# One block for the modulation, the first weights and batch 0's input stage of layer 0

### What does this kernel compute?

```python
x = L0_attn_x                                              # (8, 256, 512)
mod = (_silu(L0_c) @ L0_wmod).reshape(8, 6, 1, -1)         # L0_wmod: (512, 3072)
sa, ca, ga, sb, cb, gb = (mod[:, j] for j in range(6))
ga = (2 * (ga >= 0) - 1) * jnp.maximum(jnp.abs(ga), 0.25)  # gb likewise
h = _layernorm(x, axis=-1) * (1 + ca) + sa
x = x + ga * _L0_attn_ref(h, ...)      # scan over time, 512 features x 16 states
h = _layernorm(x, axis=-1) * (1 + cb) + sb
x = x + gb * _L0_ffn_ref(h, ...)       # Wg, Wu: (1376, 512), Wd: (512, 1376), scales ag, au, ad
...                                    # layer 1: a second modulation, attention, feed-forward

# inside _L0_attn_ref
xp = jnp.einsum('bld,rd->blr', x, x_proj_w)                # 16 + 16 + 16 columns: dt_in, B, C
dt = jax.nn.softplus(jnp.einsum('blr,dr->bld', dt_in, dt_proj_w) + dt_proj_b)
dA = jnp.exp(dt[..., None] * A)
dBx = dt[..., None] * B[:, :, None, :] * x[..., None]
# h_t = dA_t * h_(t-1) + dBx_t;  y_t = sum over states of h_t * C_t
```

### What does the change do?

The block of `prologue` and the input steps of batch 0 become one block inside `layer0`, ahead of `whole_weights`; the pipeline's block then starts with the first scan. `prologue` and `ARRIVALS` are gone, and the modulation's buffers are laid over those of layer 0: three slots for its six pieces (four before), the rows in three groups of partitions. All six modulation pieces are issued before the first piece of `w0`; pieces 3 to 5 wait for the products of pieces 0 to 2. The three pieces of layer 1 are multiplied behind batch 0's projections. The broadcast of batch 0's B and C, and pieces 3 to 8 of `w0`, are issued behind the sixth product, and VectorE's checks all follow the modulation. Batch 0's scale and shift come to `colA` by a copy from PSUM and not through memory, the gate has four instructions (six before), and the constants for layer 1 have a semaphore of their own.

```diff
-ARRIVALS = [("wmod", 0), ("wmod", 1), ("wmod", 2), ("w0", 0), ("w0", 1), ("w0", 2), ("wmod", 3), ("w0", 3),
-            ("wmod", 4), ("w0", 4), ("wmod", 5)] + [("w0", j) for j in range(5, W0N)]
...
-        prologue(nc, io, scr, w0, flag, shared)
-        whole_weights(nc, io, scr, w0, flag)
         front = Front(nc, whole, shared)
         layer0(nc, io, scr, w0, flag, front)
...
         def whole(eng, part):
-            for name, at in inputs:
-                part(name, 0, 0)
             body(None, 0, None, 1, part)
...
+        slots = (place(6, 4), front.shared[:, 0:2 * KT * D], front.shared[:, 2 * KT * D:4 * KT * D])
+        wm = lambda j: slots[j % 3].rearrange("p (k n) -> p k n", k=KT)
+        raw = place(0, 6).rearrange("p (s n) -> p s n", s=3)
...
+        group = lambda r: slice(32 * (r // 2), 32 * (r // 2) + NB)
...
+        with nc.Block() as block:
+            @block.sync
+            def _(sp):
...
+                def wmod(j):
+                    if j >= 3:
+                        sp.wait_ge(rows_ps, j - 2)
...
+                def weights(j):
+                    if j >= 3:
+                        sp.wait_ge(compared, j - 2)
...
+                sp.dma_start(cT, io["cT"]).then_inc(c_in, 16)
+                sp.dma_start(ident[:], io["ident"]).then_inc(c_in, 16)
+                wmod(0)
+                part("stats1", 0, 0)
+                for t, s in ((xpw, "xpw"), (dtw, "dtw"), (vecs, "vecs"), (A, "A_log")):
+                    sp.dma_start(t[:], io[s]).then_inc(const_in.sem, 16)
+                wmod(1)
+                wmod(2)
...
+                for j in range(3, 6):
+                    wmod(j)
+                for j in range(3):
+                    weights(j)
+                for t, s in ((front.cs, "cs"), (mask, "mask"), (front.b12, "b12")):
+                    sp.dma_start(t[:], io[s]).then_inc(late_in.sem, 16)
+                store(0)
+                sp.wait_ge(rows_ps, 6)
+                part("proj", 0, 0)
+                for j in range(3, 6):
+                    weights(j)
+                store(1)
+                for j in range(6, W0N):
+                    weights(j)
+                sp.wait_ge(stored, 16 * 6)
...
+            @block.scalar
+            def _(act):
...
+                part("stats1", 0, 0)
+                part("norm1", 0, 0)
+                for k in range(KT):
+                    act.activation(diagD[:, k], ident[:], ACT.Copy, scale=Dv(k)).then_inc(a_ready.sem, 1)
+                part("features", 0, 0)
+                part("proj", 0, 0)
...
+                part("softplus", 0, 0)
+                part("log", 0, 0)
...
+                for j in range(6):
+                    rounding(j)
...
+                part("first", 0, 0)
...
+                for j in range(6, W0N):
+                    rounding(j)
+
+            @block.vector
+            def _(dve):
...
+                def gate(out, g, q):
+
+                    link(dve.tensor_scalar(r2[q], g, -1.0, None, ALU.mult))
+                    link(dve.scalar_tensor_tensor(r2[q], r2[q], 0.25, g, ALU.max, ALU.max))
+                    link(dve.tensor_scalar(r1[q], g, 0.0, 2.0, ALU.is_ge, ALU.mult))
+                    link(dve.scalar_tensor_tensor(out, r1[q], -1.0, r2[q], ALU.add, ALU.mult))
...
+                modulation(0)
+                dve.wait_ge(cols_ps, 1)
+                dve.tensor_copy(colA[:, 0:2 * KT], pc[:, 0:2 * KT, 0]).then_inc(colA_in.sem, 16)
...
+                modulation(1)
+                modulation(2)
+                by_feature(0)
+                part("log", 0, 0)
+                dve.wait_ge(ln_ready.sem, 1)
+                part("dt", 0, 0)
+                for j in range(3, 6):
+                    modulation(j)
+                by_feature(1)
+                for j in range(W0N):
+                    check(j)
+                dve.wait_ge(compared, W0N)
+                dve.reduce_max(inexact[:, W0N:W0N + 1], inexact[:, 0:W0N], AX.X).then_inc(counted, 1)
+                part("first", 0, 0)
...
+            @block.tensor
+            def _(pe):
...
+                modulate(0)
+                pe.wait_ge(rows_sb, 2)
+                turn(0, 0)
+                modulate(1)
+                part("features", 0, 0)
+                modulate(2)
+                pe.wait_ge(const_in.sem, 64)
+                part("proj", 0, 0)
+                part("z", 0, 0)
+                pe.wait_ge(rows_sb, 6)
+                turn(0, 1)
+                turn(0, 2)
+                for j in range(3, 6):
+                    modulate(j)
...
+                for g in range(3):
+                    turn(1, g)
...
+        whole_weights(nc, io, scr, w0, flag)
+
+        block = ctx.enter_context(nc.Block())
```

More of the change, by code:

```diff
@@ L330, in front_tensor @@
         ins.then_inc(fr.qk_ps.sem, 1)
[L333 to L471, removed]
-            def by_feature(l):
-                dve.wait_ge(cols_ps, l + 1)
-                dve.tensor_copy(cols[:, l].rearrange("p b c -> p c b"), pc[:]).then_inc(cols_sb, 1)
-            dve.memset(inexact[:], 0.0).then_inc(counted, 1)
-            dve.memset(ones[:], 1.0).then_inc(counted, 1)
-            dve.wait_ge(counted, 2)
-            def check(j):
-                dve.wait_ge(rounded, j + 1)
-                src = raw[:, j % 3, 0:w0_len(j)]
-                dve.scalar_tensor_tensor(src, src, 1.0, w0[:, w0_cols(j)].bitcast(F32), ALU.mult,
-                                         ALU.not_equal, accum_out=inexact[:, j:j + 1]).then_inc(compared, 1)
-            for what, j in (("wmod", 0), ("w0", 0), ("wmod", 1), ("w0", 1), ("w0", 2), ("wmod", 2), ("w0", 3),
-                            ("cols", 0), ("w0", 4), ("wmod", 3), ("w0", 5), ("wmod", 4), ("w0", 6), ("wmod", 5),
-                            ("w0", 7), ("cols", 1), ("w0", 8)):
-                {"wmod": modulation, "w0": check, "cols": by_feature}[what](j)
-            dve.wait_ge(compared, W0N)
-            dve.reduce_max(inexact[:, W0N:W0N + 1], inexact[:, 0:W0N], AX.X).then_inc(counted, 1)
-            dve.wait_ge(sum_ps, 1)
-            dve.tensor_copy(flag[:], px[0:1, 0:1]).then_inc(flagged, 1)
@@ L615, in layer0 @@
         x2_ready = S("x2_ready", 1, ahead=1)
-        block = ctx.enter_context(nc.Block())
+        late_in, ln_ready, vec_ready, column_clear = S("late_in", 0), S("ln_ready", 0), S("vec_ready", 0), S("column_clear", 0)
         late = MI - 2
@@ L700, in whole, with sync_steps @@
             body(NB - 1, None, None, None, part)
-        @block.sync
-        def _(sp):
-            for t, s in ((xpw, "xpw"), (dtw, "dtw"), (vecs, "vecs"), (A, "A_log"), (ident, "ident"), (front.cs, "cs"),
-                         (mask, "mask"), (front.b12, "b12")):
-                sp.dma_start(t[:], io[s]).then_inc(const_in.sem, 16)
-            for s in (x2_out, *bc_in):
-                sp.sem_inc(s.sem, s.ahead)
+        def sync_steps(sp):
             def broadcast_bc(b, h):
@@ L723, in part @@
                                  ).then_inc(xa_in.sem, 16)
-                    before(sp, h_ready, b, 1)
-                    sp.dma_start(colA[:], scr["cols"][0, b]).then_inc(colA_in.sem, 16)
+                    if not (isinstance(b, int) and b == 0):
+                        before(sp, h_ready, b, 1)
+                        sp.dma_start(colA[:], scr["cols"][0, b]).then_inc(colA_in.sem, 16)
                 elif step == "proj":
@@ L759, in part, with gpsimd_steps @@
                                  ).then_inc(x2_out.sem, 16)
-            whole(sp, part)
-        @block.gpsimd
-        def _(pool):
-            pool.memset(mhalf[:], -0.5).then_inc(set_up.sem, 1)
-            pool.memset(eps[:], EPS).then_inc(set_up.sem, 1)
-            pool.memset(minus_one[:], -1.0).then_inc(set_up.sem, 1)
-            pool.memset(front.one[:], 1.0).then_inc(set_up.sem, 1)
-            pool.memset(dA[:, :, :, 0:1], 0.0).then_inc(set_up.sem, 1)
-            for j, value in enumerate((1.0, 0.0, 1.0)):
-                pool.memset(front.heads[:, j * HD:(j + 1) * HD], value).then_inc(set_up.sem, 1)
-            pool.wait_ge(set_up.sem, 8)
+            return part
+        def gpsimd_steps(pool):
             def rsqrt(b, j, ve, rs):
@@ L787, in part, with scalar_steps @@
                     front_gpsimd(pool, front, step[6:], b, i)
-            whole(pool, part)
-        @block.scalar
-        def _(act):
-            act.wait_ge(const_in.sem, 128)
-            act.wait_ge(set_up.sem, 8)
-            act.copy(front.identb[:], ident[:])
-            act.copy(front.maskb[:], mask[:])
-            act.activation(ln_one[:], minus_one[:], ACT.Ln, scale=-1.0).then_inc(set_up.sem, 1)
-            act.activation(A[:], A[:], ACT.Exp).then_inc(a_ready.sem, 1)
-            act.wait_ge(a_ready.sem, 1)
-            act.mul(A[:], A[:], -1.0).then_inc(a_ready.sem, 1)
-            for k in range(KT):
-                act.activation(diagD[:, k], ident[:], ACT.Copy, scale=Dv(k)).then_inc(a_ready.sem, 1)
-            act.wait_ge(a_ready.sem, 2 + KT)
```

(226 more changed lines are left out.)

### What does the profiler show before the change?

How to read it: one execution, slowest core, us unless ns; L and a number is a source line. 1 busy time by engine, 2 the same in 40 slices (tenths; PEclk the granted TensorE clock), 3 DMA queues, 4 the chain that set the end, 5 groups by cost and what they waited for, 6 DMA issues and landing times. The chain is left out here.

```text
span 1592.2 us, 23778 instructions
## 1 busy us (share of the span) xinstructions
PE 1340.6 (84%) x9154; PEld 1002.8 (63%) x9154; DVE 1116.7 (70%) x1042; ACT 749.0 (47%) x1547; POOL 216.0 (14%) x230
## 2 busy tenths in 40 slices
PE   5725579898898979898899878999999999999886
PEld 1214467676666767576767555867676767677665
DVE  3619999999999999999984554646454655454532
ACT  2256476656656575654543324343434343434142
POOL 0000010101001010100031111313232322222112
PEclk9856889999999999999999979999999999999898
DMA  9430211221211121121311725151515151515110
GB/s 373 168 141 28 81 59 55 78 76 66 87 66 34 59 93 54 66 87 53 100 54 61 173 85 130 52 143 49 134 60 132 61 132 56 131 41 130 27 42 20
DMA packets 61882, 140.72 MB, mean 88 GB/s; under 512 B 14401, under 2 KB 32193, under 8 KB 53633
## 3 DMA queue, kind: packets, MB, share of 16 engines
q1 hardware_dynamic: 61824, 139.94, 28.8%
HBM read 113.69 MB, written 25.69 MB: 88 GB/s over the span
## 5 line engine op out<-in xcount | busy, mean ns | idle before, releaser
L967 DVE TENSOR_TENSOR_SCAN l_early<-l_early 128x2048 f32<-128x2048 f32 x64 | 282.7, 4417 | 10.2 <-ACT l_early L810 9.4
L1023 PE MATMUL pv<-l_early,fr_ident 128*128 128x256 f32 x1024 | 244.8, 394 | 33.2 <-DVE l_early L976 33.2
L1023 PEld LDWEIGHTS pv<-l_early,fr_ident 128*128 128x128 f32 x1024 | 201.2, 199 | 79.2 <-DVE l_early L976 38.3
L1039 PE MATMUL gu<-l_h2h,w 128*128 128x256 f32 (+1 forms) x704 | 198.5, 317 | 41.4 <-DVE l_hh L993 21.3
L810 ACT ACTIVATE l_early<-l_early,l_A 128x255 f32<-128x255 f32 x512 | 210.5, 500 | 35.7 <-DVE l_early L953 33.7
L1039 PE MATMUL gu<-l_h2l,w 128*128 128x256 f32 (+1 forms) x704 | 182.8, 295 | 0.0
L1039 PEld LDWEIGHTS gu<-l_h2h,w 128*128 128x128 f32 (+1 forms) x704 | 140.9, 200 | 55.7 <-DVE l_hh L993 25.4
L1049 PE MATMUL op<-w,l_hh 128*128 128x512 f32 (+1 forms) x352 | 166.1, 600 | 8.5 <-DVE l_hh L993 8.5
L1435 DVE TENSOR_REDUCE l_nm<-l_bank 128x6 f32<-128x768 f32 x128 | 117.8, 952 | 69.1 <-PE l_bank L1529 68.3
L976 DVE TENSOR_TENSOR l_early<-l_early,shared 128x2048 f32<-128x2048 f32 x64 | 146.0, 2281 | 0.0
L939 DVE TENSOR_TENSOR l_early<-l_early,shared 128x2048 f32<-128x2048 f32 x64 | 145.3, 2270 | 0.0
(11 more groups left out here) (186 smaller groups left out, 2639.5 us busy)
## 6 DMA issues: line engine op xcount, KB each, us to landing
shared<-s_bc SPq DMA_DIRECT2D x32, 1024.0 KB, 6.6
fr_late<-s_qk SPq DMA_DIRECT2D x192, 128.0 KB, 4.3
shared<-in_wmod SPq DMA_DIRECT2D x4, 2048.0 KB, 12.9
raw<-in_w SPq DMA_DIRECT2D x8, 1024.0 KB, 13.0
s_qk<-shared SPq DMA_DIRECT2D x32, 256.0 KB, 2.2
s_qk<-fr_rpl SPq DMA_DIRECT2D x32, 256.0 KB, 2.4
shared<-in_w SPq DMA_DIRECT2D x14, 512.0 KB, 4.5
shared<-s_rows SPq DMA_DIRECT2D x24, 256.0 KB, 4.5
```

The source lines that it names most:

```text
L967: dve.tensor_tensor_scan(ws, dA[:, i % DR].rearrange("p n t -> p (n t)"), ws, 0.0, ALU.mult, ALU.add).then_inc(scanned.sem, 1)
L1023: ins = pe.matmul(ys[:, k], ident[:], w[:, s, n], start=False, stop=(h == HALF - 1 and k % 2 == 1 and n == NH - 1), skip_group_check=True)
L1039: ins = pe.matmul(gu[0:r, s, g, :], wk, hk, start=(k == 0 and part_ is h2h), stop=last)
```

### How fast was the old version?

| | us |
|---|---|
| median of 3 runs | 1597.95 |
| lowest and highest run | 1590.3, 1599.96 |
| the profiled execution, its own time | 1594.01 |
| its span | 1592.2 |
| TensorE busy | 1340.6 (84%) |
| VectorE busy | 1116.7 (70%) |
| ScalarE busy | 749.0 (47%) |
| mean granted TensorE clock | 0.931 |

### Did it help?

Change in run time: -1.2%.

| | before | after |
|---|---|---|
| median, us (6 runs each) | 1598.95 | 1577.65 |
| lowest and highest, us | 1590.3, 1602.23 | 1575.01, 1582.83 |
| profiled execution, span, us | 1592.2 | 1576.8 |
| first scan starts, us | 122.3 | 103.0 |
| last scan starts, us | 815.6 | 798.5 |

The ratio after to before is 0.9884, 95% interval 0.9864 to 0.9903: a gain of 18.5 us (15.5 to 21.7), worked out on the median before.

What follows compares the result with a forecast made beforehand. VectorE was taken to bound layer 0 from the first scan on; the merged block ending near 102 us plus the same crossing put that scan near 105, 17 us earlier, hence 1581 us, 80% range 1572 to 1592.

Steps and rivals of the forecast that it cites:

- the first scan's move reaches the end one for one: Layer 0, bounded by VectorE: whatever moves the first scan, at 122.3 us, should move the end by as much.
- TensorE's six pieces done near 66 us, the checks beginning near 74: Merged block: three pieces with batch 0's steps reach about 45 us, three more about 66; VectorE's rows and last transposes add 8.
- Seven us of stalls in the checks: Weight checks: six of nine pieces come late through three slots, with ScalarE's first decays between roundings; 7 us estimated.
- the checks come in series behind the modulation: End of the merged block: nine checks begin only near 74 us and take 19 us; the block ends near 102.
- the order gives back much of what could overlap: Load order of the merged block: gives back much of the 43 us; first scan 17 us earlier.
- 43 that could overlap: Second stage, first load of layer 0 to the scan: 43 us, mostly one engine at a time with VectorE idle.
- the crossing between the blocks stays at 2.8 us: Between the merged block's end near 102 us and the first scan near 105: same crossing as before, 2.8 us.
- the gain is the overlap: Start of the kernel: the change lays the second stage over the first; first scan 17 us earlier.
- the whole sum: Merged block added up following TensorE first: block ends near 102 us, first scan starts near 105.
- 7 us for every piece: TensorE's products in the merged block: a piece of 16 matmuls takes 7 us, the first of all some 9.
- The way to slower: TensorE's 96 matmuls: gaps leave the clock at half level, 0.43 us more each, ending at 1622 us; slower by over 1%: 0.04.
- the rival: The half-level clock on TensorE: 41 us more over 96 matmuls, ending at 1622 us; slower by over 1%: 0.04.

### Why the prediction held, and where its steps were off

The main cause of the 18.5 us gain (ratio 0.9884, 0.9864 to 0.9903) is that the first scan starts at 103.0 us and not at 122.3, 19.3 us earlier, in a layer that VectorE paces from there on. The move is the sum of three measured terms, each the difference of two kernels one step apart. The new order (all modulation pieces loaded first, all weight checks last), put alone into the old blocks, moved the first scan to 139.8 us: 17.5 us lost. The merge on top of it, with all that came with it (the shorter gate, the constants and the input loaded early, no trip of the scale through memory, the rows in three groups of partitions) and with batch 0's input steps still behind the weights, brought it to 123.1: 16.7 won. The overlap of those input steps with the modulation brought it to 103.0: 20.1 won. The terms are taken in this one sequence; the overlap together with the old order was not tried, so they need not be the same in another.

Point by point:

- **That the first scan's move reaches the end one for one.** Held. In four kernels the first scan moved by +17.5 (the order alone), +0.8 (merged, input steps last), -19.3 (the change) and -30.9 us (three checks and loads earlier) against the kernel before, and the ratios, on the medians before, make it +17.2, +1.9, -18.5 and -29.4 us. The last scan of the changed kernel leads by 17.1 us in its profile, so some 2 us slipped inside the scans of that one execution.
- **TensorE's six pieces done near 66 us, the checks beginning near 74.** Measured 64.8 and 72.6 us.
- **Seven us of stalls in the checks, from slots that come free late and from the decays between the casts.** Measured 8.1 us in four waits, all ended by a cast of ScalarE. The largest, 4.49 us, is the one behind a table load of 1.28 us, decays of 3.29 and two small casts. With the input steps last, and so no decays between the casts, the nine checks took 23.2 us from the first start to the last, and 26.2 in the changed kernel. The block ended at 101.6 us where 102 was forecast.
- **That the checks come in series behind the modulation, and so set the end of the merged block.** Shown by moving three checks and three loads ahead of layer 1's modulation: its rows came no earlier (73.3 against 72.6 us), and the scan came 11.6 us earlier, at 91.4, with a time of 1566.66 us, ratio to the kernel before 0.9816. Some 2.8 of the 11.6 us are TensorE's clock, which rose earlier in that run.
- **That the order gives back much of what could overlap.** Held in kind: 17.5 us lost when the order alone was changed, though the bytes are the same. Its size was off: 17 us forecast out of 43 that could overlap leaves 26 to the order. In the kernel before, loads, casts and checks of the weights ran between the modulation's rows, and seven of the nine checks were over when the last rows were done; behind the modulation they are one serial chain.
- **That the crossing between the blocks stays at 2.8 us.** This term was mis-sized: 1.4 us, from the end of the flag (VectorE's last step in the block) at 101.64 to the scan at 103.01. In the kernel before, the block's last store of columns was issued at 75.5 us, right ahead of the flag at 76.2; its packets moved until 77.3, and the program waits for its stores before it ends the block. With the last store issued at 91.5, well ahead of the flag at 95.7, the kernel with the order alone crossed in 1.25 us. So half of the 2.8 us was most likely the wait for that store to land; moving that store by itself was not tried. (With the input steps last, VectorE waits 2.82 us for its scan, but there ScalarE's last cast ends at 121.7, 1.3 us ahead of the scan.) The two stores, before and with the order alone:

```profile
75.52 0.40 SPq L401 DMA_DIRECT2D s_cols<-cols  x1
```

```profile
91.51 0.40 SPq L400 DMA_DIRECT2D s_cols<-cols  x1
```

- **That the gain is the overlap.** Incomplete. The prediction set the whole sum up as one stage laid over the other, and left out that the merge by itself is worth 16.7 us against the same order in separate blocks. The two traces show where. In the merged block with batch 0's input steps last the rows of layer 1 are done 5.3 us sooner (the copy of the columns at 66.6 against 71.9 us): 3.4 of these are TensorE's last three products, 0.9 VectorE's steps behind them (the gate has four instructions, not six), the rest an earlier start. And ScalarE's statistics start at 88.4 us, right behind its casts and 2 us ahead of the last check at 90.4, as constants and input are already loaded; in separate blocks they start at 108.5 us, 20.2 later and 13.8 behind the last check at 94.75, after a crossing, eight loads and two function tables. The chain from the statistics to the scan is 3.4 us longer in the merged block, which leaves 16.7. The sum came out near because the merged block was added up step by step and not as a difference. The 3.4 us of TensorE were not in it, as it has 7 us for every piece: in the merged block the last four matmuls of one piece and the first four of the next start in pairs, at most 0.02 us apart, where in the separate blocks each starts 0.42 us or more behind the one before. The merged kernel writes the rows of neighbouring pieces to different groups of 32 partitions, the old one all to the same; that this is the reason was not tested. Layer 1's three products, merged with the input steps last:

```profile
39.89 7.93 PE L1115 MATMUL gu<-l_early,l_hh 128*8 128x512 f32 x13
47.23 0.59 PE L1115 MATMUL gu<-shared,l_hh 128*8 128x512 f32 x1
47.66 0.59 PE L1115 MATMUL gu<-l_early,l_hh 128*8 128x512 f32 x1
47.67 0.59 PE L1115 MATMUL gu<-shared,l_hh 128*8 128x512 f32 x1
48.09 0.59 PE L1115 MATMUL gu<-l_early,l_hh 128*8 128x512 f32 x1
48.10 0.59 PE L1115 MATMUL gu<-shared,l_hh 128*8 128x512 f32 x1
48.52 0.59 PE L1115 MATMUL gu<-l_early,l_hh 128*8 128x512 f32 x1
48.52 10.90 PE L1115 MATMUL gu<-shared,l_hh 128*8 128x512 f32 x29
```

And with the order alone, in separate blocks:

```profile
40.95 9.19 PE L422 MATMUL pr<-wm,scT 128*8 128x512 f32 x16
49.98 13.90 PE L422 MATMUL pr<-shared,scT 128*8 128x512 f32 x32
```

- **The way to slower, a clock that stays at the half level through TensorE's gaps.** It came in part only: layer 0's pieces of 16 matmuls took 9.74, 8.73 and 7.03 us, and windows of 20 us up to 80 us were granted 1.00, 0.91, 0.83 and 0.76. Within them the level did drop: 0.57 in the mean from 22 to 26 us and 0.53 from 45 to 50, with TensorE busy throughout, both behind gaps of 0.5 to 1.6 us between its steps, so that the first matmuls of three pieces started some 0.85 us apart and not 0.43. By their starts that is under 7 us (an estimate), where the rival asked for 41. The longest stretch at the half level has next to no work in it: 0.50 from 80 to 100 us, with 0.19 us of matmul. The Trainium skill, "TensorE: Matmul & The Clock Gate", Part 1, has the half rate as the idle state, which activity lifts; this trace agrees, with 0.50 in that window.

The time, 1577.65 us, lies 3 us under the 1581 that was forecast. Some 2 us of that are the first scan, at 103.0 us where the sum had 105: the crossing and the start of the checks were 1.4 us early each, and the stalls 1.1 us longer. The rest is within the interval of the gain.

### What carries over to other kernels?

When two stages are laid over each other, add the merged stage up from the order in which each engine will do its work; the saving is not the shorter stage (here the overlap was worth 20.1 us, where the shorter stage took 43). Work that no one waits for until the block's end (here the loading, casting and checking of weights) belongs between the steps of the chain and not behind it: three checks and loads moved forward brought the first scan 11.6 us ahead, some 2.8 of them by the clock, and putting all of them last in the old blocks cost 17.5. In this program a block's end waits for its slowest engine and its last store, so look there too for what a merge can save.

### What did the hardware show that was not expected?

ScalarE's casts cost no table load, but each change between Exp and Ln did: in the changed kernel the casts at 53.07 us follow the Ln at once, and 1.28 us of table load stand ahead of Ln at 50.81, with Exp the last table function before it, and ahead of Exp at 87.52, behind the casts. The first ACTIVATE behind a table load started 1.29 us after the load did, with no further pause. The Trainium skill, "ScalarE: Activation LUTs", section "Table sets: the hidden batching unit", says that copy is in every set; the casts without a load agree. Its section "What ACT_TABLE_LOAD costs" gives about 1283 ns for the load, which the rows here match, and a drain of about 1380 ns besides, which they do not show; here the measurement decides.

```profile
50.81 1.28 ACT L689 ACT_TABLE_LOAD   x1
52.10 1.06 ACT L689 ACTIVATE fr_xa<-l_early 128x1024 f32<-128x1024 f32 x1
53.07 5.48 ACT L1012 CAST w<-l_early 128x2048 fp32r<-128x2048 f32 x3
```
